# Stage 1 of a fused graph layer: all pair products on VectorE, and k and q normalised by VectorE from PSUM

## The diff under test

The pair products of all 8 heads are made by VectorE, in two operations of 4 heads. VectorE multiplies k and q with `fac` straight from PSUM; ScalarE squares straight from PSUM, and the copy `qk` is gone. GpSimd gets `var_e`, the power that gives `rstd`, `shift`, `ssm` and `fac`; ScalarE makes `xn`. The 8 attention columns are projected along with x instead of in products of their own, and the bias product is over 128 rows, of which 126 are zero, instead of 2. There is one bank for the transposes instead of two, and v and x have a bank each.

```diff
-        def pairs(eng, u, g, r0, r1):
+        def pairs(eng, u, g):
...
-                feat[:, u, R * g + r0:R * g + r1, 0:NF]...
+                feat[:, u, R * g:R * g + R, 0:NF]...
 # GpSimd
                 def step(t, u, div):
-                    pool.wait_ge(s_fac, t + 1)
-                    pool.wait_ge(s_qk, t + 1)
...
-                    pool.tensor_tensor(k, qk[:, u, D:2 * D]..., fac[:, u, H:2 * H]..., ALU.mult).then_inc(s_kn, 1)
...
-                    pairs(pool, u, 1, PH, R).then_inc(s_kkp, 1)
...
-                    pool.tensor_tensor(q_all[:, t, :]..., qk[:, u, 0:D]..., fac[:, u, 0:H]..., ALU.mult).then_inc(s_qn, 1)
+                    if inside(t + 3, TILES):
+                        pool.wait_ge(s_mv, t + 4)
+                        wait(pool, s_rstd, t + 2)
+                        pool.tensor_tensor(var_e[:, 1 - u:2 - u], mv[:, 1 - u, 1:2], eps_t[:], ALU.add).then_inc(s_ve, 1)
+                        pool.wait_ge(s_ve, t + 4)
+                        wait(pool, s_xn, t + 2)
+                        pool.tensor_tensor(rstd[:, 1 - u:2 - u], var_e[:, 1 - u:2 - u], half_t[:], ALU.pow
+                                           ).then_inc(s_rstd, 1)
+                        pool.wait_ge(s_rstd, t + 4)
+                        pool.sem_inc(s_met[1], 1)
+                        pool.tensor_scalar(shift[:, 1 - u:2 - u], mv[:, 1 - u, 0:1], rstd[:, 1 - u:2 - u], -1.0,
+                                           ALU.mult, ALU.mult).then_inc(s_shift, 1)
+                    if inside(t, TILES):
+                        pool.wait_ge(s_ss, t + 1)
+                        wait(pool, s_norm, t - 1)
+                        pool.sem_inc(s_met[1], 1)
+                        for at, least in ((0, (EPS / SCALE) ** 2), (H, EPS ** 2)):
+                            pool.tensor_scalar(ssm[:, u, at:at + H], ss[:, u, at:at + H], least, None, ALU.max
+                                               ).then_inc(s_ssm, 1)
+                        pool.wait_ge(s_rn, t + 1)
+                        wait(pool, s_qn, t - 1)
+                        wait(pool, s_kn, t - 1)
+                        pool.tensor_tensor(fac[:, u, :], rnorm[:, u, :], gain[:], ALU.mult).then_inc(s_fac, 1)
+                        wait(pool, s_kv, t - 1)
+                        pool.wait_ge(s_kn, t + 1)
...
 # ScalarE
+                    if inside(t + 2, TILES):
+                        act.wait_ge(s_shift, t + 3)
+                        wait(act, s_tp, t + 1)
+                        act.activation(xn[:, u, :], x_all[:, t + 2, :], ACT.Identity, bias=shift[:, u:u + 1],
+                                       scale=rstd[:, u:u + 1]).then_inc(s_xn, 1)
...
-                        act.activation(qk[:, u, :], p_qk[u][0:PT, :], ACT.Copy).then_inc(s_qk, 1)
-                        act.wait_ge(s_qk, t + 1)
                         wait(act, s_ss, t - 1)
-                        act.activation(qk_sq[:, u, :], qk[:, u, :], ACT.Square).then_inc(s_sq, 1)
-                        act.wait_ge(s_ssm, t + 1)
+                        act.activation(qk_sq[:, u, :], p_qk[u][0:PT, :], ACT.Square).then_inc(s_sq, 1)
+                        act.wait_ge(s_ssm, 2 * (t + 1))
                         wait(act, s_rn, t - 1)
                         act.activation(norm[:, u, :], ssm[:, u, :], ACT.Sqrt).then_inc(s_norm, 1)
...
 # TensorE
+                def project_qk(u):
+                    pe.matmul(p_qk[u][0:PT, :], ones_r[:], b_two[:, 0:2 * D], start=True, stop=False)
+                    for i, (xT, w, k) in enumerate(PASSES):
+                        mm = pe.matmul(p_qk[u][0:PT, :], xT[:, u, k, :], w[:, k, 0:2 * D], start=False, stop=i == 5)
+                    mm.then_inc(s_qkmm, 1)
+                def project_vx(u):
+                    pe.matmul(p_v[0:PT, 0:D], ones_r[:], b_two[:, 2 * D:3 * D], start=True, stop=False)
+                    for i, (xT, w, k) in enumerate(PASSES):
+                        pe.matmul(p_v[0:PT, 0:D], xT[:, u, k, :], w[:, k, 2 * D:3 * D], start=False, stop=i == 5)
+                        mm = pe.matmul(p_x[0:PT, 0:D + 2 * GH], xT[:, u, k, :], w[:, k, 3 * D:WC], start=i == 0,
+                                       stop=i == 5)
+                    mm.then_inc(s_vxmm, 1)
...
-                        wait(pe, s_qk, t - 1)
+                        wait(pe, s_sq, t - 1)
+                        wait(pe, s_kn, t - 1)
+                        wait(pe, s_qn, t - 1)
...
 # VectorE, the whole step in its new order
                 def step(t, u, div):
...
                     # xT_lo(t+1); ss(t); bn_stats(t+3)
+                    if inside(t - 1, TILES):
+                        dve.wait_ge(s_wrap, t)
+                        wait(dve, s_kv, t - 2)
+                        pairs(dve, 1 - u, 0).then_inc(s_kk, 1)
                     if inside(t + 3, TILES):
                         dve.wait_ge(s_stat, t + 4)
...
                         dve.bn_aggr(mv[:, 1 - u, :], stats[:, 1 - u, :]).then_inc(s_mv, 1)
                     if inside(t, TILES):
                         dve.wait_ge(s_norm, t + 1)
                         wait(dve, s_fac, t - 1)
                         dve.reciprocal(rnorm[:, u, :], norm[:, u, :]).then_inc(s_rn, 1)
+                    if inside(t - 1, TILES):
+                        pairs(dve, 1 - u, 1).then_inc(s_kk, 1)
                     if inside(t, TILES):
+                        dve.wait_ge(s_fac, t + 1)
+                        wait(dve, s_kv, t - 1)
+                        wait(dve, s_d16, t - 1)
+                        dve.tensor_tensor(kv[:, u, :, 1 + HD:1 + 2 * HD], p_qk[u][0:PT, D:2 * D]...,
+                                          fac[:, u, H:2 * H]..., ALU.mult).then_inc(s_kn, 1)
+                        dve.tensor_tensor(q_all[:, t, :]..., p_qk[u][0:PT, 0:D]...,
+                                          fac[:, u, 0:H]..., ALU.mult).then_inc(s_qn, 1)
```

More of the change, by code:

```diff
@@ L176, in build_a @@
         b_lo = q_all[0:2, 43:46, :].rearrange("p t d -> p (t d)")
-        b_two = sb("b_two", [2, 3 * D], F32R)
-        ones2 = sb("ones2", [2, PT], F32R)
-        floor2 = sb("floor2", [PT, 2 * H])
+        b_two = sb("b_two", [128, 3 * D], F32R)
+        ones_r = sb("ones_r", [128, PT], F32R)
         gain = sb("gain", [PT, 2 * H])
         eps_t = sb("eps_t", [PT, 1])
+        half_t = sb("half_t", [PT, 1])
         FILLS_A, BI_A = 24, 4
@@ L189, in build_a @@
         mv = sb("mv", [PT, 4, 2])
-        std = sb("std", [PT, 2])
+        var_e = sb("var_e", [PT, 2])
         rstd = sb("rstd", [PT, 2])
+        shift = sb("shift", [PT, 2])
         xn = sb("xn", [PT, 2, D])
@@ L196, in build_a @@
         sq_full = sb("qk_sq", [128, 2, 2 * D])
-        qk, qk_sq = qk_full[0:PT], sq_full[0:PT]
+        qk_sq = sq_full[0:PT]
         attn, attn_w = qk_full[:, 0, :].rearrange("p (a n) -> p a n", a=2), sq_full[:, 0, :].rearrange("p (a n) -> p a n", a=2)
@@ L213, in build_a @@
         x5 = sb("x5", [128, G, H, ND])
-        p_t = [ps("p_t0"), ps("p_t1")]
+        p_t = ps("p_t")
         p_qk = [ps("p_qk0"), ps("p_qk1")]
-        p_vx = ps("p_vx")
+        p_v, p_x = ps("p_v"), ps("p_x")
         p_acc = [ps("p_acc0"), ps("p_acc1")]
         p_sum = ps("p_sum")
+        p_turn = [p_t, p_x]
         s_cst, s_w, s_bias = sem("s_cst"), sem("s_w"), sem("s_bias")
@@ L225, in build_a @@
         s_x = [sem("s_x0"), sem("s_x1")]
-        s_stat, s_mv, s_std, s_rstd, s_xn = sem("s_stat"), sem("s_mv"), sem("s_std"), sem("s_rstd"), sem("s_xn")
+        s_stat, s_mv, s_ve, s_rstd, s_shift, s_xn = (sem("s_stat"), sem("s_mv"), sem("s_ve"), sem("s_rstd"),
+                                                     sem("s_shift"), sem("s_xn"))
         s_tp, s_hi, s_lo = sem("s_tp"), sem("s_hi"), sem("s_lo")
-        s_alrmm, s_qkmm, s_vxmm = sem("s_alrmm"), sem("s_qkmm"), sem("s_vxmm")
-        s_alr, s_ar, s_qk, s_v, s_xt = sem("s_alr"), sem("s_ar"), sem("s_qk"), sem("s_v"), sem("s_xt")
+        s_qkmm, s_vxmm = sem("s_qkmm"), sem("s_vxmm")
+        s_alr, s_v, s_xt = sem("s_alr"), sem("s_v"), sem("s_xt")
         s_sq, s_ss, s_ssm, s_norm, s_rn, s_fac = (sem("s_sq"), sem("s_ss"), sem("s_ssm"), sem("s_norm"),
@@ L235, in build_a @@
         s_bp = sem("s_bp")
-        s_kkp, s_acc = sem("s_kkp"), sem("s_acc")
+        s_acc = sem("s_acc")
         s_met = [sem("s_met_dve"), sem("s_met_pool")]
         s_fin, s_ct = sem("s_fin"), sem("s_ct")
-        W_READY = 6
-        PH = 2
-        def pairs(eng, u, g, r0, r1):
-            k = kv[:, u, R * g + r0:R * g + r0 + 1, 1 + HD:2 + HD]
+        W_READY, INITS = 6, 8
+        def pairs(eng, u, g):
+            k = kv[:, u, R * g:R * g + 1, 1 + HD:2 + HD]
             return eng.tensor_tensor(
-                feat[:, u, R * g + r0:R * g + r1, 0:NF].rearrange("p h (d i) -> p h d i", d=ND),
-                view(k, 0, [[KVW, r1 - r0], [0, ND], [1, HD]]), view(k, 0, [[KVW, r1 - r0], [1, ND], [1, HD]]), ALU.mult)
+                feat[:, u, R * g:R * g + R, 0:NF].rearrange("p h (d i) -> p h d i", d=ND),
```

(121 more changed lines are left out.)

## What the kernel has to compute

```python
xn = layernorm(x)                                   # 6250 x 256
xt = xn @ weight                                    # graph part, 4 heads x 64
alpha_l, alpha_r = (xt . attn_l), (xt . attn_r)     # per node and head
q, k, v = (xn @ Wqkv.T + bqkv), 8 heads x 32
qn = normalize(q * scale) * (scale * temperature)   # x / max(|x|, 1e-12)
kn = normalize(k) * scale
v1 = concat([ones, v]) ; vN = v1 / N
kv_mod = einsum('bhni,bhnj,bhne->bhije', kn, kn, vN)  # needs the products kn_i * kn_j of each node
kv     = einsum('bhnd,bhne->bhde', kn, vN)
vsum   = sum(vN)
# y = A*(qn qn kv_mod) + scale^2*(qn kv) + scale^4*vsum ; y / y_norm ; @ Wproj.T ; then the experts
```

## Where the time went without the edit

| what | value |
|---|---|
| time, median of 3 runs | 1366.94 us (1365.89 to 1368.33) |
| span of the profiled execution | 1362.7 us |
| busy share, whole span | PE 88%, DVE 76%, ACT 51%, POOL 59% |
| busy, 200 to 300 us (stage 1) | PE 92.39, DVE 88.18, ACT 32.53, POOL 88.51 us of 100 |
| granted TensorE clock, 200 to 300 us | 0.97 |
| PE transposes, idle before them, 100 to 400 us | 24.0 us, released by DVE xn 23.4 |
| mean us of small DVE operations in stage 1 | bn_stats 0.41, xn 0.52, ssm 0.57, reciprocal of norm 0.23, fac 0.21, bn_aggr 0.17, reciprocal of std 0.16 |

### One profiled run, no edit

The page is one execution under the profiler, slowest core; times in us unless marked ns, Lnnn a source line. Parts: engine busy times, 40 slices in busy tenths (PEclk is TensorE's granted clock), DMA queues, the critical chain, the costliest instruction groups (busy, mean ns, idle before and its releaser), DMA issues. The chain is left out here.

```text
span 1362.7 us, 29375 instructions
## 1 busy us (share of the span) xinstructions
PE 1200.8 (88%) x9695; PEld 908.9 (67%) x9695; DVE 1033.3 (76%) x2112; ACT 699.9 (51%) x1560; POOL 807.4 (59%) x663
## 2 busy tenths in 40 slices
PE   3998989898997699988998989984599999999993
PEld 2655555555554477766776767763599899999993
DVE  3888888888887589788888888765467676777764
ACT  2333333333332577656665665651466666666662
POOL 4888888888898577667666776754003231313133
PEclk9999999999898799999998999996699999999997
DMA  2111111111112211111111111231313142323200
GB/s 80 57 54 52 52 53 54 55 52 51 50 47 18 57 36 33 45 43 41 39 44 40 40 40 41 60 99 45 108 49 86 56 110 65 104 65 111 73 14 15
DMA packets 69439, 76.16 MB, mean 56 GB/s; under 512 B 29497, under 2 KB 58394, under 8 KB 69251
## 3 DMA queue, kind: packets, MB, share of 16 engines
q1 hardware_dynamic: 41990, 55.61, 14.1%
q0 software_dynamic: 26688, 18.77, 5.9%
q10 hardware_dynamic: 696, 0.95, 0.2%
HBM read 41.94 MB, written 35.90 MB: 57 GB/s over the span
## 5 line engine op out<-in xcount | busy, mean ns | idle before, releaser
L1274 POOL DMA_INDIRECT out<-res,token x64 | 98.6, 1541 | 305.9 <-DVE res L1447 291.3
L801 ACT ACTIVATE sq<-p_sel 128x500 f32<-128x500 f32 (+1 forms) x425 | 226.9, 576 | 95.3 <-PE p_sel L880 92.8
L246 DVE TENSOR_TENSOR feat<-kv 125x2048 f32<-125x2048 f32 x100 | 216.9, 2169 | 38.0 <-POOL kv L320 37.5
L880 PE MATMUL p_sel<-q_hlT,sel 128*128 128x250 f32 x800 | 179.0, 327 | 10.3 <-ACT sq L801 10.3
L246 POOL TENSOR_TENSOR feat<-kv 125x1024 f32<-125x1024 f32 x50 | 165.0, 3300 | 4.2
L1392 DVE TENSOR_TENSOR h_lo<-h,h_hi 128x492 fp32r<-128x492 f32 x128 | 84.9, 667 | 98.3 <-ACT h_hi L1300 97.2
L880 PEld LDWEIGHTS p_sel<-q_hlT,sel 128*128 128x128 f32 x800 | 125.1, 195 | 51.5 <-ACT sq L801 30.8
L1371 PE MATMUL p_o<-w_hi,h_hi 128*123 128x256 f32 x512 | 146.2, 286 | 1.2 <-DVE h_lo L1392 1.0
L1371 PE MATMUL p_o<-w_hi,h_lo 128*123 128x256 f32 x512 | 143.8, 281 | 0.0
L1371 PE MATMUL p_o<-w_lo,h_hi 128*123 128x256 f32 x512 | 143.7, 281 | 0.0
L1296 ACT ACTIVATE h<-p_h,b_now 128x492 f32<-128x492 f32 x128 | 85.1, 665 | 75.0 <-PE p_h L1348 68.4
(11 more groups left out here) (207 smaller groups left out, 3070.8 us busy)
## 6 DMA issues: line engine op xcount, KB each, us to landing
q_all<-in_w SPq DMA_DIRECT2D x16, 1024.0 KB, 9.3
slots<-blank SPq DMA_DIRECT2D x24, 334.4 KB
slot_rows<-slots SPq DMA_DIRECT2D x16, 501.6 KB
table<-t_st SPq DMA_DIRECT2D x50, 127.0 KB
x_all<-in_x SPq DMA_DIRECT2D x50, 125.0 KB
out<-row SPq DMA_DIRECT2D x25, 250.0 KB
out<-res,token POOLq DMA_INDIRECT x64, 5.2
q_all<-in_b SPq DMA_DIRECT2D x1, 984.0 KB
```

Of the source, the lines that this page charges most:

```text
L246: return eng.tensor_tensor(feat[:, u, R * g + r0:R * g + r1, 0:NF].rearrange("p h (d i) -> p h d i", d=ND), view(k, 0, [[KVW, r1 - r0], [0 ...
L801: act.activation(o, p_sel[k % 3][:, 0:n], ACT.Square).then_inc(s_sqd, 1)
L880: mm = pe.matmul(bank[:, c * NP:(c + 1) * NP], sel[:, (head % 2) * CH + ch, :], q_hlT[:, p, head // 2, :], start=True, stop=True)
L1274: pool.indirect_dma_start(out, bass.IndirectOffsetOnAxis(ap=token[:, (2 * p + b - 2) % 4, i:i + 1], axis=0), res[:, b, i, :], None, bounds ...
```

## Forecast, written ahead of the run

VectorE and GpSimd together were taken to bound stage 1, at 8.1 us a tile. After the change 6.8 + 2.15 + 0.4 is 9.35 us, 1.25 to 1.3 more; times 50 about +64, so 1431 us, range 1400 to 1460.

## Timing with the edit

The kernel now needs 3.0% more time.

| | before | after |
|---|---|---|
| time, median of 4 runs each | 1367.24 us (1365.89 to 1368.33) | 1405.3 us (1404.36 to 1411.03) |
| ratio | | 1.0298, interval 1.0275 to 1.0322 |
| span of the profiled execution | 1362.7 us | 1403.5 us |
| start of the first and last `ss` | 30.7 and 426.4 us | 33.2 and 469.0 us |
| one tile, mean of those 49 steps | 8.08 us | 8.89 us |

The 49 steps between the first and the last `ss` take 435.8 us in place of 395.7, so 40.1 us more. Nearly the whole difference of the spans (40.8) lies there. Every engine is busy for less of the time, and yet the stage is longer: a wait has come up. (Part of VectorE's busy time before was itself waiting: its product of 2048 elements lasted 3156 ns in the mean then, and 2250 ns now.)

The account below looks back on a forecast made before the run.

Parts of the forecast that it names:

- the chain: Stage 1 tile loop: VectorE's reciprocal idles behind bn_aggr, GpSimd's var_e, pow, shift, ssm, then norm; 2.0 to 2.3 us a tile.
- VectorE's work without waits: Stage 1 tile: VectorE's instructions alone about 7.2 us, or 6.8 with the overlap of neighbours.
- The power: GpSimd's pow in the wait before VectorE's reciprocal, priced at up to 0.73 us.
- The three small operations: Three more small operations in the wait before VectorE's reciprocal, about 0.17 us each.
- the gaps: Semaphores and the 0.2 us gaps between dependent operations before VectorE's reciprocal, some 0.7 us.
- VectorE's order decides: Stage 1: TensorE, 92% busy, gets shorter work, about 6 us a tile, so VectorE's order of work decides.
- the wait for fac: VectorE's k waits for fac, which cannot run before the second pair product is over; about 0.4 us a tile.
- the steady step: One stage 1 tile at 9.35 us, 1.25 to 1.3 us more than before; times 50, about +64 us.
- The strongest way to the other side: GpSimd's small operations much quicker or their chain covered: 7.3 us a tile, kernel near 1327 us; chance of faster 0.05.

## Afterwards

### Why the prediction was right in sign and mechanism, and too high in size

The forecast was 1431 us (1400 to 1460), slower by 64 us; measured were 1405.3 us, slower by 38, near the low end of the range.

**What makes the changed kernel slower: one wait of 2.27 us in every tile but the last three, in VectorE's own step.** VectorE issues bn_aggr for tile t+3 and then the reciprocal of norm for tile t. The two have nothing to do with one another, but on GpSimd, which works in order, ssm of tile t stands behind var_e, pow and shift of tile t+3, and these wait for that bn_aggr. So VectorE idles for five small GpSimd operations and a root. Three runs show it. With the power exchanged for an addition, 0.38 us shorter, the wait was 0.38 us shorter and the kernel took 1387.6 us, 17.7 less. With ssm moved ahead of the three on GpSimd and xn moved behind the square on ScalarE, and nothing taken off VectorE, the kernel took 1345.3 us, 60 less than as changed and 21 less than before the change. And with ssm alone put back on VectorE it took 1374.8 us, since fac then stood behind the same chain. The changed kernel has a test of its own at its end: the last three tiles have no tile t+3, so the chain is missing, and there VectorE waits 0.58 us before the reciprocal, for ssm alone, which the pair product holds back. So of the 2.27 us some 1.7 are the chain's.

**The change's other parts were a gain that this wait ate.** The forecast put VectorE's work without waits at 6.8 us a tile; it is 9.07 - 2.27 - 0.11 = 6.69 us, under the 8.1 us that a tile took before, when six heads' pair products on VectorE and two heads' on GpSimd took turns. That sum was right. So the same instructions of VectorE made the stage faster than before once most of the wait was gone: 7.69 us a tile in the run with the two blocks moved.

**The chain was priced right in total, with errors inside it that cancel.** Forecast 2.0 to 2.3 us from the rows of like operations (the terms add up to 2.35 at the most); measured 2.27. The power, read as up to 0.73 us from an operation on two elements a row, took 0.57 on one. The three small operations, put at 0.17 us each, took 0.71 us together and not 0.5 (shift 0.27, the two halves of ssm 0.44), and the gaps came to 0.59 us, not 0.7. That the total fits so closely is in part luck.

**TensorE did not set the time.** The forecast held that VectorE's order decides, though TensorE was 92% busy. With the bias product widened to 128 rows in the kernel before, TensorE's busy time fell from 276.0 to 257.5 us in 300 us, and the time stayed within the measurement (0.9983, 0.9957 to 1.0009). In the changed kernel TensorE waited 75.7 us in 300 for VectorE's pair products. Its work was forecast at about 6 us a tile, and it was busy for 6.4 to 7.0. Its granted clock was lower after the change (0.922 over the whole span, 0.949 before), but that is not what made the stage slow: between 100 and 400 us the mean granted clock was 0.86, 0.95 and 0.86 in the three stretches of 100 us, and every tile took 9.06 or 9.07 us in all of them.

**The step that was mis-sized, first: the wait for fac.** The forecast took 0.4 us after the second pair product, since fac could not run before the product was over. VectorE idled 0.11 us. fac had been issued while the product ran, lasted 2.13 us beside it, and was over 0.07 us after it (209.65 against 209.58). Of an operation that is held back in this way only the tail comes after; its full duration must not be added. That is 0.29 us a tile, 14 us of the forecast's 64.

**Second: the steady step was multiplied by all 50 tiles.** The chain is there only while there is a tile t+3 to normalise. The last three tiles have none, and the intervals between their sums of squares are 6.96 and 6.62 us in place of 9.07; the first interval, before any pair product, is 5.4 us. Over the 49 steps the mean is 8.89 us, 0.81 more than before, where a steady step is about 1.0 more. That takes some 9 to 10 us off. The two errors and small ones at either end (2.5 us later at the first `ss`, 1.8 us less behind the last) make the spans 40.8 us apart and not 64.

**The strongest way to the other side** was 1327 us, if the chain were covered. It was not, in the kernel as changed; with two blocks moved most of it was, and the time came to 1345 us. What remains there is 0.90 us a tile, as `shift` is held back to the end of the pair product and ssm stands behind it on GpSimd.

### What to carry to other kernels

Before moving small operations to an idle engine, write down that engine's new order beside the order of the engine that waits for it, and look for an operation of tile t that stands behind work for tile t+3: the busy share of the idle engine says nothing of it. A chain that is moved must be followed through every in-order engine it touches: with var_e, pow and shift moved behind ssm on GpSimd alone, VectorE's wait before the reciprocal fell from 2.27 to 0.49 us, but the kernel took 1489.0 us, 84 more than as changed, because xT_hi stood behind xn on ScalarE and xn waited for the chain. When the steady step is multiplied by the number of tiles, leave out the tiles at the ends that lack the operation in question.

### What the runs showed of the hardware

- A product of two SBUF tensors on VectorE held off each small GpSimd operation that became ready while it ran: fac (16 elements) lasted 2.13 us beside it and 0.22 alone, var_e (one element) 2.17 and 0.19, shift 1.73 and 0.27, the two halves of ssm 2.27 together and 0.44. Each was over within 0.04 to 0.3 us of the product's end. The Trainium skill, "SBUF — State Buffer", section "Who interferes with whom", says that a VectorE instruction with two SBUF inputs contends with a GpSimd instruction that reads SBUF; these rows agree. It also says that one with at most one SBUF input, outside the 2-port modes, does not; q and xT_lo, with one input in PSUM, ran beside wrap (L337), which kept its 0.55 us (0.54 before).
- The other way round the traces show both. In the kernel before, GpSimd's pair product began first, and VectorE's, which began 0.04 us later, lasted 4.24 us in place of 2.29:

```profile
205.68 2.13 POOL L246 TENSOR_TENSOR feat<-kv 125x1024 f32<-125x1024 f32 x1
205.72 4.24 DVE L246 TENSOR_TENSOR feat<-kv 125x2048 f32<-125x2048 f32 x1 [0.94 <-POOL kv L320]
```

  But for the power it is otherwise: with the two blocks moved, GpSimd's pow began at 206.61 and lasted 0.56 us, VectorE's pair product began at 206.72, in the midst of it, and took its usual 2.27 us. No run isolates what makes the difference.
- On GpSimd the power of one element a row took 0.57 us, an addition of the same shape 0.19 us; between pow and shift, which takes its result as a scalar, lie 0.21 us.
